# Layer 3 without its turned state, and layer 4's first tiles written among layer 3's last steps

### Which function is being tuned?

```python
x = _layernorm(x + _L1_attn_ref(x, Wq, Wk, Wv, Wo, lambda_init), axis=-1)          # layer 3
x = _layernorm(x + _L1_xattn_ref(x, ctx_2048, ctx_2048, gamma), axis=-1)           # layer 4
x = _layernorm(x + _L1_ffn_ref(x, ...), axis=-1)                                   # layer 5
...
x = _layernorm(x + _L3_xattn_ref(x, ctx_2048, mask_BxS2_bk0), axis=-1)             # layer 10

def _L1_attn_ref(x, Wq, Wk, Wv, Wo, lambda_init):   # 16 heads, t = 128
    attn1, attn2 = softmax(causal(q1 @ k1.T * SCALE)), softmax(causal(q2 @ k2.T * SCALE))
    diff_attn = attn1 - sigmoid(lambda_init) * attn2
    return concat_heads(diff_attn @ v) @ Wo

def _L1_xattn_ref(q, k, v, gamma):                  # q is (8, 128, 256); 8 heads over the 128 rows
    qk = einsum('bhdq,bhdl->bhql', qh, kh) / sqrt(16)
    return gamma * einsum('bhql,bhdl->bhdq', softmax(qk), vh).reshape(B, Dv, Lq)
```

### Which lines change?

Layer 3 no longer turns its state: the transposes into bank 7 and the copies to `XT` are gone, and the counts `xturned` and `xt` of that layer are 0. Where layer 4 turned its own state it waited on the last of those copies; now it waits on layer 3's last `added`.

Layer 4's first work is written into layer 3's loops: the parity vector at the start of layer 3 on VectorE, the first keys and values on GpSimd in step 60, the scores of round 0 on TensorE in step 66, their two maxima on VectorE in steps 68 and 69, their exponentials on ScalarE in step 69. For this the exponentials `E`, the first of two key and value buffers, `OZ`, `par` and the maxima lie in `CR`, and the score banks start at bank 2. Since `E` covers the place of layer 10's mask, `dve_mask` moves from ahead of layer 4 into layer 5 (`LargeAndSmallExperts`), ahead of its step 6.

```diff
             else:
-                N[_l] = Ends(*stage(added=8, aggr=8, rstd=8, normed=8, xturned=8, xt=8))
+                turns = 0 if _l == 3 else 8
+                N[_l] = Ends(*stage(added=8, aggr=8, rstd=8, normed=8, xturned=turns, xt=turns))
...
         def need_state_bank(e, l, b):
             if b:
                 e.wait_ge(*N[l].xt.at(b))
+            elif l == 4:
+                e.wait_ge(*N[3].added.at(8))
             elif l > 0 and l != 7:
...
                         self.pe_scores(e, i)
                     for job in self.jobs(i):
                         self.pe_job(e, job)
-                    if i >= 63:
+                    if i == 66:
                         e.wait_ge(*T.biased.at(64))
-                        pe_turn_state(e, self.l, i - 63)
-                pe_turn_state(e, self.l, 7)
+                        layers[4].pe_scores(e, 0)
 
             def dve_job(self, e, job):
...
+                layers[4].dve_parity(e)
                 self.X.dve(e)
                 e.wait_ge(*T.lam.at(1))
...
                         self.dve_job(e, ("o", i - 6))
+                    if i >= 68:
+                        layers[4].dve_max(e, i - 68)
                     if 0 <= i - 3 < 64:
...
                     for job in self.jobs(i):
                         self.act_job(e, job)
-                    if i >= 63:
-                        act_copy_state(e, self.l, i - 63)
-                act_copy_state(e, self.l, 7)
+                    if i == 69:
+                        layers[4].act_exps(e, 0)
 
...
                         split(i // 8 + 1)
+                    if i == 60:
+                        layers[4].pool_front(e)
                     if i >= 62:
...
                 room = plain()
                 self.P = room.ring(2, 4096)
-                self.KB = room.ring(2, 512)
-                self.VZ = room.ring(2, 512)
-                self.OZ = room.take(64)
-                self.par = room.take(2)
-                self.E, self.OS = room.ring(4, 512), room.ring(2, 512)
-                self.m = room.ring(4, 4)
+
+                early = Room((CR[:, 512:4608].bitcast(F32), 2048), (CR[:, 7168:10368].bitcast(F32), 1600))
+                self.E, self.OS = early.ring(4, 512), room.ring(2, 512)
+                self.KB = [early.take(512), room.take(512)]
+                self.VZ = [early.take(512), room.take(512)]
+                self.OZ, self.par = early.take(64), early.take(2)
+                self.m = early.ring(4, 4)
...
+            @staticmethod
+            def score_bank(i):
+                return banks[(i + 2) % 4]
+
+            def pe_scores(self, e, v):
+                T = self.T
+                b, r = divmod(2 * v, 8)
+                qc, hp = divmod(r, 4)
+                need_x(e, self.l, b)
+                e.wait_ge(*T.keyed.at(b + 1))
+                e.wait_ge(*T.exped.at(2 * v - 2))
+                for x in range(2):
+                    s = slice(32 * (hp + x), 32 * (hp + x + 1))
+                    t = e.mm(self.score_bank(2 * v + x), X[s, b, tok(qc)], self.KB[b % 2][s, :], True, True)
+                t.then_inc(T.scored.sem, 1)
...
                 for v in range(42):
...
+                    if 0 < v < 32:
+                        self.pe_scores(e, v)
...
+            def dve_parity(self, e):
+                e.wait_ge(s_c, 48)
+                e.red(self.par, cfc("bm16").rearrange("p (n h) -> p h n", h=2), ALU.add).then_inc(self.T.parity.sem, 1)
+
+            def dve_max(self, e, i):
+                T = self.T
+                e.wait_ge(*T.scored.at(i // 2 + 1))
+                e.wait_ge(*T.exped.at(i - 3))
+                e.red(self.m[i % 4][:, 0:2], self.score_bank(i).rearrange("p (h w) -> p h w", h=2), ALU.max,
+                      negate=True).then_inc(T.maxed.sem, 1)
...
-                e.red(self.par, cfc("bm16").rearrange("p (n h) -> p h n", h=2), ALU.add).then_inc(T.parity.sem, 1)
-                for i in range(83):
+                for i in range(2, 83):
                     if i < 64:
-                        e.wait_ge(*T.scored.at(i // 2 + 1))
-                        e.wait_ge(*T.exped.at(i - 3))
-                        e.red(self.m[i % 4][:, 0:2], banks[i % 4].rearrange("p (h w) -> p h w", h=2), ALU.max,
-                              negate=True).then_inc(T.maxed.sem, 1)
+                        self.dve_max(e, i)
...
+            def act_exps(self, e, v):
+                T = self.T
+                for i in (2 * v, 2 * v + 1):
+                    e.wait_ge(*T.maxed.at(i + 1))
+                    e.wait_ge(*T.turned.at(i // 2 - 1))
+                    for h in range(2):
+                        s = slice(256 * h, 256 * (h + 1))
+                        t = e.act(self.E[i % 4][:, s], self.score_bank(i)[:, s], ACT.Exp, bias=self.m[i % 4][:, h:h + 1])
+                    t.then_inc(T.exped.sem, 1)
...
+                    if 0 < v < 32:
+                        self.act_exps(e, v)
...
+            def pool_keys(self, e, b):
+                e.wait_ge(*self.T.scored.at(4 * (b - 1)))
+                e.tt(self.KB[b % 2].rearrange("p (h n) -> p h n", h=2),
+                     CX[:, b, :].unsqueeze(1).broadcast_to([128, 2, 256]),
+                     self.par.unsqueeze(2).broadcast_to([128, 2, 256]), ALU.mult).then_inc(self.T.keyed.sem, 1)
...
+            def pool_values(self, e, b):
+                T = self.T
+                e.wait_ge(*T.valued.at(b - 1))
+                for h in range(2):
+                    to = self.values(b)[:, :, h, :].rearrange("p c (s h d) -> p c s h d", h=2, d=16)[:, :, :, h, :]
+                    t = e.e.tensor_copy(to, CT[:, :, tok(b)].rearrange("p c (s h d) -> p c s h d", h=2, d=16)[:, :, :, h, :])
+                t.then_inc(T.vplaced.sem, 1)
...
+            def pool_front(self, e):
+                T = self.T
+                e.wait_ge(s_y, 32)
+                e.wait_ge(*T.parity.at(1))
+                self.pool_keys(e, 0)
+                e.e.memset(self.VZ[0], 0.0).then_inc(T.zeroed.sem, 1)
+                e.e.memset(self.OZ, 0.0).then_inc(T.zeroed.sem, 1)
+                e.wait_ge(*T.zeroed.at(2))
+                for h in range(2):
+                    e.e.memset(self.OZ[:, 48 * h:48 * h + 16], 1.0).then_inc(T.ones.sem, 1)
+                e.wait_ge(*T.ones.at(2))
+                self.pool_values(e, 0)
...
-                e.wait_ge(s_y, 32)
-                e.wait_ge(*T.parity.at(1))
-                for b in range(11):
+                e.e.memset(self.VZ[1], 0.0).then_inc(T.zeroed.sem, 1)
+                e.wait_ge(*T.zeroed.at(3))
+                for b in range(1, 11):
                     if b < 8:
...
+                        self.pool_keys(e, b)
+                        self.pool_values(e, b)
...
             def dve_route(self, e, j):
+                if j == 6:
+                    layers[10].dve_mask(e)
                 if j:
...
                 e = Engine(raw, s_own["dve"])
                 for layer in layers:
-                    if layer is layers[4]:
-                        layers[10].dve_mask(e)
                     layer.dve(e)
```

More of the change, by code:

```diff
@@ L1608, in pe @@
                 for v in range(42):
-                    if v < 32:
-                        b, r = divmod(2 * v, 8)
-                        qc, hp = divmod(r, 4)
-                        need_x(e, l, b)
-                        e.wait_ge(*T.keyed.at(b + 1))
-                        e.wait_ge(*T.exped.at(2 * v - 2))
-                        for x in range(2):
-                            s = slice(32 * (hp + x), 32 * (hp + x + 1))
-                            t = e.mm(banks[(2 * v + x) % 4], X[s, b, tok(qc)], self.KB[b % 2][s, :], True, True)
-                        t.then_inc(T.scored.sem, 1)
+                    if 0 < v < 32:
+                        self.pe_scores(e, v)
                     if 1 <= v <= 32:
@@ L1664, in act @@
                 for v in range(42):
-                    if v < 32:
-                        for i in (2 * v, 2 * v + 1):
-                            e.wait_ge(*T.maxed.at(i + 1))
-                            e.wait_ge(*T.turned.at(i // 2 - 1))
-                            for h in range(2):
-                                s = slice(256 * h, 256 * (h + 1))
-                                t = e.act(self.E[i % 4][:, s], banks[i % 4][:, s], ACT.Exp, bias=self.m[i % 4][:, h:h + 1])
-                            t.then_inc(T.exped.sem, 1)
+                    if 0 < v < 32:
+                        self.act_exps(e, v)
                     if 1 <= v <= 32:
```

18 lines of the change are left out of this document (removed).

### What does the profiler show before the change?

The page is one execution under the profiler, slowest core; times in us unless marked ns, Lnnn a source line. Parts: engine busy times, 40 slices in busy tenths (PEclk is TensorE's granted clock), DMA queues, the critical chain, the costliest instruction groups (busy, mean ns, idle before and its releaser), DMA issues.

```text
span 2107.8 us, 30014 instructions
## 1 busy us (share of the span) xinstructions
PE 1858.5 (88%) x11146; PEld 1440.5 (68%) x11160; DVE 1253.2 (59%) x2718; ACT 1014.5 (48%) x2260; POOL 618.5 (29%) x654
## 2 busy tenths in 40 slices
PE   8998898789889779789999979876999788999796
PEld 6885776667777644478888865655888644555585
DVE  3555784466666745544444454685444567888666
ACT  3124784254454447623333322663333369889232
POOL 1212100132232321112222224442222234888322
PEclk9998897899999979889999989986999898999888
DMA  5005402100010110023332310000323101000011
GB/s 211 26 26 120 72 2 93 41 1 7 35 38 1 38 38 1 1 74 123 110 107 98 127 59 1 1 10 31 118 98 102 50 1 38 1 1 1 0 61 41
DMA packets 25622, 105.57 MB, mean 50 GB/s; under 512 B 3642, under 2 KB 9530, under 8 KB 21508
## 3 DMA queue, kind: packets, MB, share of 16 engines
q1 hardware_dynamic: 23316, 101.87, 14.2%
q0 software_dynamic: 1728, 1.58, 0.7%
q10 hardware_dynamic: 432, 0.20, 0.0%
HBM read 97.56 MB, written 6.07 MB: 49 GB/s over the span
## 4 chain that ended last, share of the span: by engine, by line
PE 67%; DVE 14%; ACT 9%; issue 4%; POOL 3%; DMA 2%; SPq 0%; POOLq 0%; DVEq 0%; ACTq 0%
PE ps L145 60%; PE ps L262 6%; ACT AR L148 4%; DVE AR L162 3%; DVE AR L151 2%; DVE Y L151 2%; DVE AR L159 1%; POOL AR L151 1%; DVE stt L325 1%; POOL R L151 1%; DMA AR<-sq 1%; DVE X L156 1%; DVE W L159 1%; POOL rs L151 1%; ACT AR L1680 1%
## 5 line engine op out<-in xcount | busy, mean ns | idle before, releaser
L145 PE MATMUL ps<-R 128*128 128x512 f32 (+3 forms) x4944 | 879.1, 343 | 55.7 <-POOL R L151 33.1
L145 PEld LDWEIGHTS ps<-R 128*128 128x128 f32 (+1 forms) x4944 | 750.4, 194 | 171.9 <-issue 30.9
L151 POOL TENSOR_TENSOR R<-W,R 128x768 fp32r<-128x768 f32 (+2 forms) x106 | 181.5, 1724 | 600.8 <-ACT R L1934 496.0
L148 ACT ACTIVATE AR<-AR 128x128 f32<-128x128 f32 (+4 forms) x585 | 277.4, 549 | 162.0 <-DVE AR L162 106.7
L151 DVE TENSOR_TENSOR AR<-ps,AR 128x512 f32<-128x512 f32 (+5 forms) x266 | 137.5, 536 | 239.8 <-PE ps L145 220.0
L262 PEld LDWEIGHTS ps<-cf,AR 128*128 128x128 f32 (+1 forms) x1168 | 145.8, 148 | 168.2 <-issue 61.0
L262 PE MATMUL ps<-cf,AR 128*128 128x128 f32 (+1 forms) x1168 | 193.6, 290 | 53.2 <-POOL AR L151 14.0
L1960 ACT CAST R<-AR 128x512 fp32r<-128x512 f32 x148 | 92.0, 622 | 304.1 <-DVE AR L151 294.4
L145 PE MATMUL ps<-W,AR 128*128 128x256 f32 (+3 forms) x1200 | 212.3, 353 | 22.1 <-ACT AR L1370 12.5
L145 PE MATMUL ps<-AR 128*32 128x256 f32 (+4 forms) x1600 | 188.0, 337 | 10.3 <-DVE AR L151 7.6
L145 PEld LDWEIGHTS ps<-W,AR 128*128 128x128 f32 (+2 forms) x1200 | 156.9, 164 | 55.0 <-issue 20.5
(11 more groups left out here) (186 smaller groups left out, 2048.2 us busy)
## 6 DMA issues: line engine op xcount, KB each, us to landing
W<-in_wts SPq DMA_DIRECT2D x14, 1920.0 KB, 7.9
AR<-shd SPq DMA_DIRECT2D x32, 512.0 KB, 3.6
W<-in_wts SPq DMA_DIRECT2D x4, 2048.0 KB, 8.5
AR<-shd SPq DMA_DIRECT2D x20, 384.0 KB, 3.4
W<-in_wts SPq DMA_DIRECT2D x5, 1280.0 KB, 7.5
AR<-shd SPq DMA_DIRECT2D x20, 256.0 KB, 3.9
W<-in_wts SPq DMA_DIRECT2D x2, 1536.0 KB, 7.7
AR<-shd SPq DMA_DIRECT2D x20, 128.0 KB, 3.7
```

The source lines that it names most:

```text
L145: return self.e.matmul(o, l, r, start=start, stop=stop, skip_group_check=True)
L148: return self.e.activation(o, i, f, bias=bias, scale=scale)
L151: return self.e.tensor_tensor(o, a, b, op)
```

### How fast was the old version?

| what | value |
|---|---|
| median of 3 runs | 2112.47 us (2110.99 to 2131.47) |
| the profiled execution | 2109.85 us, of which its span is 2107.8 |
| TensorE busy | 1858.5 us, 88% of the span |
| VectorE, ScalarE, GpSimd busy | 1253.2, 1014.5, 618.5 us |
| granted TensorE clock over the span | 0.93 |

### What happened to the run time?

The kernel now needs 0.58% less time.

| | before | changed |
|---|---|---|
| median of the runs, us | 2114.31 (20 runs) | 2106.27 (20 runs) |
| ratio, 95% interval | | 0.9942 (0.9917 to 0.9967) |
| ratio, measured a second time (19 and 10 runs) | | 0.9935 (0.9895 to 0.9974) |
| profiled run, us (span) | 2109.85 (2107.8) | 2109.45 (2107.3) |

The change makes the kernel faster by 0.6%, about 12 us in the mean (the medians lie 8.0 apart), with 7 to 17.5 in the interval; the forecast of 16.4 us (0.9922) lies in both intervals, and "within 1%" is what came. The two profiled runs, though, end at the same time, and a reader who compares only spans would find no gain. Where the time went is seen at the ends of the layers. Timeline of VectorE, each layer's last normalisation (start, length): first of the kernel before, for layers 0, 1, 2 and 4.

The account below looks back on a forecast made before the run. Bound: the 31.4 us from VectorE's step 64 of layer 3 to layer 4's first turning. Turning moves from 761.80 to 745.4, 16.4 us less: 2109.85 becomes 2093.45, plus 2.6 for the median 2096.1; range 2089.5 to 2102.5.

Parts of the forecast that it names:

- within 1%: Whole kernel: time no more than about 1% (21 us) from before, chance 0.75; faster 0.22, slower 0.03.
- Turns removed: Layer 3, steps 64 to 69: without transposes and copies VectorE's queue limits, 2.74, 2.74, 1.74, then 1.43 us a step.
- rival of half clock in the drain: End of layer 3: TensorE stays at half clock, output products come late, gain only 10.6 us, 2101.9; chance 0.13.
- Maxima added: Layer 3, steps 68 and 69: two maxima lengthen VectorE's queue by 0.65 us each.
- Scores in step 66: Layer 3: scores delay step 67's output product by 1.0 us, between 0 at full clock and 3.8 at half.
- Entry: Start of layer 4: scores for tiles 2 and 3 take 2.01 us at half clock; turning begins at 745.4.
- Rounds 1 to 4 at 0.50: Layer 4's first four rounds: the clock is at 0.50, as in the kernel before.
- full-clock rival: Layer 4's entry and first rounds run at clock 1.00: gain 22.4 us, 2090.1; chance 0.27.
- What comes next: Layer 4 behind the first turning: next maxima and exponentials late by no more than a few tenths at full clock.
- GpSimd's front: Layer 3, step 60: keys, a clearing, ones and copies on GpSimd, 2.8 us at most; cost 0, without cover 0.8.
- The mask: Moved from the boundary to before layer 5's step 6: starts 1.05 us late, caught up one step on; cost 0.
- The sign that I named for it: Layer 5's step 7: a pause of TensorE there would show the step on the mask wrong.

Follow-up runs that it names:

- scores_late: Changed kernel with layer 4's first scores behind layer 3's last output product and both maxima behind the last sum: 14.01 us from step 64 to first turning; ratio 0.9942.
- turns_out_2: Kernel before with only layer 3's transposes and copies of its state removed, second profiled run: 23.06 us from step 64 to layer 4's first turning.
- scores_two: Changed kernel with layer 4's second pair of scores also moved into layer 3, first four maxima from step 67 on: ratio to before 0.9881.
- after_copy_2: The changed kernel, nothing altered, profiled a third time: 14.89 us from step 64 to first turning, layers 3 and 4 in 475.6 us.
- after_copy: The changed kernel, nothing altered, profiled a second time: 13.55 us from step 64 to first turning, layers 3 and 4 in 475.6 us.
- mask_only: Kernel before with only layer 10's mask moved to layer 5: 27.38 us from step 64 to layer 4's first turning.

### Why the prediction came out as it did

The forecast gain, 16.4 us to the first turning, was right in size: 17.86 in the profiled pair (31.41 to 13.55), 15.14 between the two runs that had the same spell at 0.50 (30.03 to 14.89). In layers 3 and 4 as wholes it is 16.1 to 17.0, in whole runs 0.9942 and 0.9935, whose intervals hold it. Of its steps some were right and some wrong in ways that cancelled.

- *Turns removed: right in the link, wrong in what limits next.* In steps 64 and 65 VectorE's queue is as full as summed (steps of 2.65 and 2.69 us against 2.74) and the products are there when it asks. But the last sum does not wait for it: the chain above reaches it by the ring between TensorE and ScalarE, 2.10 us a step (2.75 where the scores stand). The rival of half clock in the drain reckoned with just this ring; at full clock I left it out. The sum had 1.43 a step and 0.65 for a maximum in two of them, 2.08: nearly the same number. So the end of the last sum, 11.95 us behind step 64 without the price of the scores, came out right (11.75 in scores_late) by luck; where there are no maxima the reckoning failed, in turns_out_2.
- *Maxima added: priced 1.3, cost nothing.* They fit into VectorE's waits for that ring (0.53 and 0.70 of them in steps 67 to 69 of turns_out_2; none moved the last sum in scores_two).
- *Scores in step 66: priced 1.0, cost 0.68.* I had the price at nothing for full clock, since the product of step 67 would be there when VectorE asks. It was (the sum at 759.24 waits for nothing), but the two products behind it follow the ring: a pair of scores takes 1.06 us of TensorE, a wait for the copy covers a part, and 0.68 reach the last sum (scores_late, and turns_out_2 against after_copy_2).
- *Entry: half clock was forecast, it was full.* The clock fell 3.9 us behind the first turning (4.3 in after_copy_2), not before it. The scores took 1.06 in place of 2.01, and with the last sum ending 0.5 earlier (12.43 in place of 12.95) that makes 13.55 of the forecast 15.0.
- *Rounds 1 to 4 at 0.50: right,* in all three profiled runs: 17.98 us from first turning to value products against 17.53. The full-clock rival (0.27) did not hold for this kernel, though it does for scores_late: 21.3 us off layers 3 and 4 there, where the rival had 22.4. The Trainium skill (TensorE: Matmul & The Clock Gate, What's actually happening) has activity release the throttle; the window from 769 to 785 above, 15.75 of 16.00 us busy at 0.50, speaks against it taken as a matter of busy time alone, as the earlier trace rows did.
- *What comes next: "nothing late by more than a few tenths" was wrong.* The second turning waits 1.58 us. I followed the maxima and the exponentials and left out the copy of the first round, which stands behind four exponentials on ScalarE. scores_two had 1.5 us of it.
- *GpSimd's front: taken at 0, cost 0.42.* The step with the front took 3.48 us in place of 3.06, in every run that had it. The cover that I named, an add and statistics ahead of the join, does not help, because the join itself is stretched. Timeline of VectorE, then GpSimd, changed kernel:

```profile
740.75 0.76 DVE L151 TENSOR_TENSOR AR<-AR 128x256 f32<-128x256 f32 x1
```

```profile
740.19 1.04 POOL L151 TENSOR_TENSOR CR<-CX,CR 128x512 f32<-128x512 f32 x1
```

The join takes 0.76 us beside the keys, 0.39 alone. The Trainium skill (SBUF — State Buffer, Who interferes with whom) says that a VectorE instruction with two SBUF inputs and a GpSimd instruction that reads SBUF exclude each other; the trace agrees here, where the join ended 0.28 us behind the keys (741.51 and 741.23), and in layer 5 with 1.35 against 0.68.
- *The mask: taken at 0, cost 0.48* in the loop of layer 5. The bound of 1.05 was the delay of the first step, and the path that I followed, from VectorE's product by ScalarE to TensorE, caught up nearly all of it as forecast. I left out what else stands in ScalarE's queue behind that product: the cast of the next weights, whose subtraction on GpSimd TensorE needs. The sign that I named for it, a pause of TensorE in layer 5's step 7, came.

### What carries over to other kernels?

When a link is taken out of a chain, look for the next ring through all engines, not only for the queue of the engine that waited: here a product, a value product and a copy set 2.10 us, and in its gaps two maxima were free while a pair of scores was not. An instruction that is moved under cover costs not only its own engine's time: ask which two-input instruction of VectorE it will meet on GpSimd, and what else stands behind the delayed work in the queues of the other engines: here the weights of the next step, for which TensorE then waited. A gain of ten us in a program whose other layers differ by twenty from run to run is read at marks around the layers that changed, in several profiled runs, and not from two spans.

### What did the runs show that was not expected?

- TensorE's clock has both levels for the same rounds. Scores and turnings of layer 4's rounds 1 to 4 ran at 0.50, with TensorE 98% busy, when it had fallen at the entry, and at 1.00, 74% busy, when it had not. Behind the first turning TensorE was about as busy in both (2.41 of 4.40 us changed, 2.39 of 4.40 with late scores); why it fell in one and not in the other, three times of three against none of two, is not settled.
- Layer 1 took 198 to 222 us with one and the same list of instructions: between 300 and 340 us the granted clock was 0.91 in the profiled run of before, where it took 198, and 0.73 in that of the change, where it took 218. Layers 6 and 7 together took 180 us in most runs, 186 in after_copy and 191 in three (after_copy_2, scores_late and mask_only). Whether a change earlier in the program makes one form likelier was not tried with enough runs to say.
